# Small TensorE products of an attention step split into halves with 64 weight columns

## The chip, the cores and the metric

The kernel runs on one core of one Trainium2 chip. The metric is the device time of one execution in microseconds (us); less is better.

## What is computed

A block of two mixture-of-experts layers around a gated-delta-rule attention, on x of shape (4, 512, 256), all in float32:

```python
x = x + 0.5 * ffn(layernorm(x))
x = x + attn(layernorm(x))
x = x + 0.5 * ffn(layernorm(x))
```

The change touches only `attn`. It has 16 groups of heads (one q/k head and two v heads of 128 each) and 4 batch entries. For each pair of (batch, group): project to q, k, two v and two z; causal convolution with 4 taps and silu; then for each v head and chunk of tokens

```python
M    = strictly_lower(k_beta @ k.T * decay)
T    = inverse(I + M)                      # unit lower triangular
w    = T @ (v_beta - ... k state)          # new values
out  = q*exp(g) @ state + (q @ k.T * decay) @ w
state = state * exp(g_last) + k.T @ w
```

then the rms norm of the output, the gate with silu(z), and the output projection, added to x. The kernel works in chunks of 128 tokens, so `T` is the inverse of a 128x128 lower triangular matrix, 8 of them per step (4 chunks, 2 heads).

## The kernel before, in words

The attention runs 64 steps (`STEPS = BATCH * HQK`), one for each batch entry and head group, as a software pipeline of three stages: body `n` does the projection, taps and silu of step `n+2` (`proj`, `tap`, `conv`, `silu`, `lengths`, `k_turn`, `gram`), the decay and the block inverses of step `n+1` (`dmat`, `decay`, `within`, `nn`, `extract`, `prep`, `spread`, `level`, `pow`), and the last merges of the inverse, the recurrence over 4 chunks and the output of step `n` (`place`, `x1`, `y1`, `x2`, `f`, `wx`, `aw`, `kq`, `gate`, `square`, `sums`, `wout`, `evict`). Each engine walks a list written out by hand, `ORDERS`, in strict order; semaphores tie the lists together. A body on TensorE begins with `dmat` and ends with `wout.3`.

**The inverse.** The eight 128x128 matrices are cut in 32x32 blocks. The diagonal blocks are inverted by five doubling levels: `level.c` is 8 products (L1342), whose weights are the 128x128 block-diagonal power `BDT[:, t, :]` and whose moving data are 32 columns (c = 0 and 4) or 64 columns (c = 1 to 3) of `PU`. ScalarE copies the power out of PSUM (`pow`, L1093), VectorE transposes it in 32x32 blocks (L1197), adds (L1199), and POOL (L1003) and VectorE (L1144) spread it over the block diagonal for the next level. Then the blocks are merged in pairs, twice. `x1` (L1348) multiplies the matrix with the even inverse blocks, `y1` (L1354) the inverse with that; this fills the 64x64 diagonal blocks. `x2` (L1359) and `f` (L1365) do the same for the lower left 64x64 block of each matrix. All four are 8 products of 128 weight columns by 64 moving columns. Between them ScalarE copies quarter blocks of 32 partitions (`x1_copy`, `y1_copy`, `yt_copy`, L1029) or halves of 64 partitions (`x2_copy` L1113, `f_copy` L1116, one instruction each), always with an output from PSUM bank 4. Only blocks of the result are used: of `x2` the lower 64 rows, of `f` the upper 64.

**The column sums.** `lengths` (L1302) and `sums` (L1400) are 8 products each of a 128-column tile of squares with one column of ones.

**The recurrence.** Per chunk `wx` (L1383) waits for the finished inverse (chunk 0, `vv_ready`, which `f_copy` raises) or for VectorE's `r`; ScalarE scales the result to `w` (L1121); `aw` (L1389, L1392, L1393) uses it; VectorE updates the state (L1224, L1228); `kq` (L1374) uses the state; VectorE forms `r` (L1217).

**Shared resources.** `level` and the merges use the same PSUM bank 4, so `level.0` of the next step waits for `f_copy`. `proj`, `v_turn`, `k_turn`, `lengths` and `wout` share banks 0 and 1. The feed-forward layers already have products with 64 weight columns, whose outputs alternate between PSUM partitions 0 to 63 and 64 to 127 (L547 and L567).

Of the kernel before, what the change touches and what calls it, by code (L numbers as in the profile page):

```python
# [13 lines left out]
P = 128  # L14
# [128 lines left out]
def ffn(nc, n, swdge, X, XNT, cst, ps, dram, x_src, out_dst, prefix):  # L143

    with ExitStack() as ctx:
# [473 lines left out]
    "POOL": """  # L619
        conv_w rows within spread.0 spread.1 qe spread.2 spread.3 gates squares spread.4 root length""".split(),  # L620
# [149 lines left out]
def attention(nc, X, XNT, cst, ps, dram, x_src, out_dst):  # L770

    with ExitStack() as ctx:
        def sb(name, shape, dt=F32):
            return ctx.enter_context(nc.sbuf_tensor("attn_" + name, shape, dt))
# [42 lines left out]
        X2 = sb("low_2", [P, (HC + 1) * 2 * BLK])  # L817
# [25 lines left out]
        WORK = ps[:, 4, :].rearrange("p (c i) -> p c i", c=HC)  # L843
# [111 lines left out]
        def _(pool):  # L955
            shc = [P, NC, NB, BLK]
            for t in (VV, VE, X1, WA, YN):
                pool.memset(t[:, :, :], 0.0).then_inc(tiles_zero, 1)
            pool.memset(X2[:, :], 0.0).then_inc(tiles_zero, 1)
# [61 lines left out]
        def _(act):  # L1021
# [12 lines left out]
            def body(n, p):  # L1034
                m, s, o = n + 1, n + 2, 1 - p
                for name, c, heads in parts(n, ACT_ORDER):
# [64 lines left out]
                    elif name == "x1_copy":  # L1101
                        act.wait_ge(x1_done, n + 1)
                        quads(X1, WORK, [(1, 0, 1, 0), (3, 1, 3, 1)]).then_inc(x1_copied, 1)
                    elif name == "y1_copy":
                        act.wait_ge(y1_done, n + 1)
                        quads(WA, WORK, [(1, 0, 1, 0)], -1.0)
                        quads(YN, WORK, [(1, 0, 1, 0), (3, 0, 3, 1)], -1.0).then_inc(y1_copied, 1)
# [3 lines left out]
                    elif name == "x2_copy":  # L1111
                        act.wait_ge(x2_done, n + 1)
                        nc.scalar.activation(X2[P // 2:P, 0:HC * 2 * BLK], ps[P // 2:P, 4, :], ACT.Copy).then_inc(x2_copied, 1)  # L1113
                    elif name == "f_copy":
                        act.wait_ge(f_done, n + 1)
                        nc.scalar.activation(VV[0:P // 2, :, P // 2:P], WORK[0:P // 2, :, :], ACT.Copy, scale=-1.0  # L1116
# [383 lines left out]
```

## Time and profile before

| | |
|---|---|
| median of 3 runs | 4067.36 us (4059.93 to 4075.06) |
| profiled execution, its own time | 4054.88 us |
| its span, first to last instruction | 4053.0 us |
| mean granted TensorE clock | 0.902 of 2.4 GHz |
| PE (matmul) busy | 3572.4 us, 88% |
| PEld (weight load) busy | 2882.9 us, 71% |
| DVE busy | 2382.7 us, 59% |
| ACT busy | 1827.0 us, 45% |
| POOL busy | 1357.2 us, 33% |

A float32 product shows in the profile as two weight loads (PEld) and two matmuls (PE); these pairs are called passes below. The duration printed for a matmul reaches to its modelled end and overlaps the next one, so what a group of products takes is read from start to start of neighbouring groups. The attention's loop lies between about 200 and 3850 us of the span. Windows are in us from the start of the span; the granted clock is 1.00 at 2.4 GHz and 0.50 at 1.2 GHz.

### The profile page before, as it was taken

How to read it: one execution, taken by the hardware profiler on the slowest of the kernel's cores; microseconds unless marked ns; L12 is line 12 of the kernel's file. 1: busy time of each engine (PE TensorE's matmuls, PEld its weight loads, DVE VectorE, ACT ScalarE, POOL GpSimd, SP SyncE). 2: the span in 40 equal slices, each digit the busy share in tenths (PEclk: the TensorE clock that was granted, in tenths of full speed). 3: DMA queues.
4: the chain of work that ended last, by engine and by line, in shares of the span. 5: the costliest groups of instructions: out<-in, count | busy, mean ns of one | idle time of the engine just before them, and what ended most of it. 6: DMA issues, size and time to landing. Idle time of an engine off the chain costs nothing. (4 is left out here: it accounts for less than half of the span.)

```text
span 4053.0 us, 63292 instructions
## 1 busy us (share of the span) xinstructions
PE 3572.4 (88%) x21232; PEld 2882.9 (71%) x21232; DVE 2382.7 (59%) x4984; ACT 1827.0 (45%) x4163; POOL 1357.2 (33%) x1263
## 2 busy tenths in 40 slices
PE   5628999999999999999999999999999999999765
PEld 3425777777777777777777777777777777777643
DVE  5455656666666566666656666656565666665345
ACT  2114555454455444544455544445554544544121
POOL 2503333333333333333333333323333333333123
PEclk8858999899999899999989999989999999998687
DMA  7710000000000000000000000000000000000186
GB/s 274 258 72 26 27 31 31 29 30 30 25 31 31 26 31 31 28 31 23 31 26 31 31 31 28 31 23 31 26 31 31 31 28 26 29 31 18 54 298 234
DMA packets 65770, 219.54 MB, mean 54 GB/s; under 512 B 11969, under 2 KB 21185, under 8 KB 65729
## 3 DMA queue, kind: packets, MB, share of 16 engines
q1 hardware_dynamic: 59584, 200.14, 14.4%
q0 software_dynamic: 6144, 18.88, 1.5%
q8 instruction: 22, 0.36, 0.0%
q14 instruction: 20, 0.16, 0.0%
HBM read 177.83 MB, written 41.16 MB: 54 GB/s over the span
## 5 line engine op out<-in xcount | busy, mean ns | idle before, releaser
L1003 POOL TENSOR_TENSOR attn_pow_blocks<-attn_pow_t,c_bd 128x512 f32<-128x512 f32 x320 | 443.7, 1386 | 1305.3 <-DVE attn_pow_t L1197 954.7
L1288 PE MATMUL ps<-xn_t,attn_w_qkvz 128*128 (+1 forms) x1536 | 747.6, 610 | 19.2 <-DMA attn_w_qkvz<-in_w_qkvz 16.8
L1342 PE MATMUL ps<-attn_pow_inv,attn_pow_blocks 128*128 128x64 f32 (+1 forms) x5120 | 686.2, 290 | 42.8 <-DVE attn_pow_blocks L1144 42.8
L1342 PEld LDWEIGHTS ps<-attn_pow_inv,attn_pow_blocks 128*128 128x128 f32 x5120 | 659.1, 208 | 59.0 <-DVE attn_pow_blocks L1144 50.9
L1173 DVE SCALAR_TENSOR_TENSOR attn_conv_out<-ps,attn_conv_w,attn_conv_out 128x511 f32<-128x511 f32 (+2 forms) x768 | 572.6, 746 | 105.9 <-ACT attn_conv_out L1044 87.8
L1144 DVE TENSOR_TENSOR attn_pow_blocks<-attn_pow_t,c_bd 128x512 f32<-128x512 f32 x320 | 476.1, 1488 | 2.2
L1121 ACT ACTIVATE attn_w<-ps,attn_c 128x128 f32<-128x128 f32 x512 | 175.0, 366 | 623.7 <-PE ps L1383 623.3
L1288 PEld LDWEIGHTS ps<-xn_t,attn_w_qkvz 128*128 128x128 f32 x1536 | 267.4, 194 | 213.2 <-issue 207.3
L1249 DVE SCALAR_TENSOR_TENSOR x<-ps,attn_out_rms,x 128x256 f32 (+1 forms) x512 | 235.9, 482 | 271.6 <-PE ps L1410 265.2
L1410 PE MATMUL ps<-attn_w_out,attn_out_gated 128*128 128x256 f32 x1024 | 357.5, 511 | 2.4 <-DVE x L1249 2.4
L1410 PEld LDWEIGHTS ps<-attn_w_out,attn_out_gated 128*128 128x128 f32 x1024 | 261.4, 263 | 51.4 <-issue 3.8
L994 POOL TENSOR_TENSOR attn_n_full<-attn_decay,c_strict 128x128 f32<-128x128 f32 x64 | 29.2, 457 | 764.9 <-issue 761.5
L1208 DVE STREAM_TRANSPOSE attn_inv_low_t<-attn_inv_low 128x256 f32<-128x256 f32 x64 | 28.5, 446 | 362.3 <-ACT attn_inv_low L1029 362.3
L1389 PE MATMUL ps<-attn_w,attn_k_tok 128*128 128x128 f32 x768 | 172.0, 307 | 43.3 <-ACT attn_w L1121 43.1
L1393 PE MATMUL ps<-attn_attn_t,attn_w 128*128 128x128 f32 x1024 | 205.7, 284 | 0.0
L1093 ACT ACTIVATE attn_pow_inv<-ps 128x256 f32<-128x256 f32 x256 | 97.4, 381 | 225.7 <-PE ps L1342 225.7
L1029 ACT ACTIVATE attn_inverse<-attn_pow_inv 32x256 f32<-32x256 f32 x256 | 105.9, 414 | 206.3 <-DVE attn_pow_t L1205 204.1
L1383 PE MATMUL ps<-attn_r,attn_inverse 128*128 128x128 f32 x768 | 131.5, 294 | 75.8 <-DVE attn_r L1217 75.8
L1044 ACT ACTIVATE attn_conv_out<-ps,attn_conv_w 128x512 f32<-128x512 f32 x256 | 175.2, 684 | 49.3 <-PE ps L1288 47.7
L1383 PEld LDWEIGHTS ps<-attn_r,attn_inverse 128*128 128x128 f32 x768 | 109.3, 192 | 118.4 <-DVE attn_r L1217 88.7
L1217 DVE SCALAR_TENSOR_TENSOR attn_r<-ps,attn_scalars,attn_v_tok 128x128 f32<-128x128 f32 x384 | 122.3, 345 | 119.6 <-PE ps L1374 114.8
L1066 ACT ACTIVATE attn_k_tok<-ps,attn_scalars 128x128 f32<-128x128 f32 x512 | 139.3, 383 | 98.4 <-PE ps L1295 98.4
(235 smaller groups left out, 6711.8 us busy)
## 6 DMA issues: line engine op xcount, KB each, us to landing
attn_w_qkvz<-in_w_qkvz SPq DMA_DIRECT2D x64, 768.0 KB, 4.3
attn_decay_rows<-decay_rows SPq DMA_DIRECT2D x64, 512.0 KB, 3.7
chosen_rows<-ffn_gx SPq DMA_DIRECT2D x16, 1536.0 KB, 19.3
ffn_gu_w<-in_gate_up SPq DMA_DIRECT2D x32, 768.0 KB, 6.9
ffn_gu_w<-chosen_rows SPq DMA_DIRECT2D x32, 768.0 KB, 7.2
attn_w_out<-in_w_out SPq DMA_DIRECT2D x64, 256.0 KB, 2.6
ffn_dn_w<-in_down SPq DMA_DIRECT2D x32, 384.0 KB, 9.0
token_rows<-ffn_xn_and_weights SPq DMA_DIRECT2D x2, 2048.0 KB, 20.4
```

What stands on the lines that cost most here:

```text
L1003: pool.tensor_tensor(BDT[:, 0:NC, :].rearrange("p c (b i) -> p c b i", b=NB), bc(PT[:, 0:NC, :].unsqueeze(2), shc), bc(cst["bd"][:, :].rea ...
L1044: nc.scalar.activation(Y[:, c, :], ps[:, b, :], ACT.Copy, scale=cw[:, c * TAPS + 3:c * TAPS + 4]).then_inc(tap3, 1)
L1121: nc.scalar.activation(WS[h][:, :], wx(h), ACT.Copy, scale=cc[p][:, c, h:h + 1]).then_inc(w_ready[h], 1)
L1144: nc.vector.tensor_tensor(BDT[:, NC:HC, :].rearrange("p c (b i) -> p c b i", b=NB), bc(PT[:, NC:HC, :].unsqueeze(2), shc), bc(cst["bd"][:, ...
L1173: ins = nc.vector.scalar_tensor_tensor(out=Y[:, c, k:], in0=ps[:, b, 0:SEQ - k], scalar=cw[:, w:w + 1], in1=Y[:, c, k:], op0=ALU.mult, op1 ...
L1249: ins = nc.vector.scalar_tensor_tensor(out=xt, in0=ps[:, b, h * D:(h + 1) * D], scalar=rs[:, h, t:t + 1], in1=xt, op0=ALU.mult, op1=ALU.add)
L1288: last = nc.tensor.matmul(ps[:, b, :], W[:, a, c * P:(c + 1) * P], XNT[:, a, bass.ds((s // HQK) * SEQ, SEQ)], start=a == 0, stop=a == DH - 1)
L1342: last = nc.tensor.matmul(LEVEL[:, lo:hi, t, :], BDT[:, t, :], PU[:, lo:hi, t, :], start=True, stop=True)
L1383: nc.tensor.matmul(wx(h), VV[:, h * NC + c, :], R[h][:, :] if c else VS[p][:, h, 0, :], start=True, stop=True).then_inc(wx_done[h], 1)
L1389: nc.tensor.matmul(ks(h), KT[p][:, h, c, :], WS[h][:, :], start=True, stop=True)
L1393: nc.tensor.matmul(o_ps(h, c), WS[h][:, :], AT[p][:, h, c, :], start=c == 0, stop=True).then_inc(aw_done[h], 1)
L1410: last = nc.tensor.matmul(ps[:, b, h * D:(h + 1) * D], OT[:, h, c * P:(c + 1) * P], WO[:, h, :], start=True, stop=True)
```

## The change

Each product of `level`, `x1`, `y1`, `lengths` and `sums` becomes two, with weight columns 0 to 63 and 64 to 127, whose outputs go to PSUM partitions 0 to 63 and 64 to 127. In `x1` and `y1` each half also has only 32 moving columns, the block that it needs. `x2` and `f` stay at 8 products, but with 64 weight columns each; consecutive matrices go to the lower and the upper half of the partitions. Their copies on ScalarE (`x2_copy`, `f_copy`) become two instructions, one per half. The orders of all four engines are written anew.

```diff
 ORDERS = {
     "PE": """
-        dmat.a x1 v_turn dmat.b y1 proj.0 x2 f proj.1 wx.0.b wx.0.a aw.0.b aw.0.a level.0 kq.1.a kq.1.b proj.2
-        wx.1.b wx.1.a level.1 aw.1.a aw.1.b proj.3 kq.2.a kq.2.b wx.2.a wx.2.b aw.2.b aw.2.a kq.3.b kq.3.a
-        level.2 wx.3.b wx.3.a proj.4 aw.3.a aw.3.b level.3 proj.5 sums k_turn lengths level.4 wout.0 wout.1 gram
+        dmat.a x1 v_turn dmat.b y1 proj.0 x2 proj.1 f wx.0.b wx.0.a aw.0.b aw.0.a level.0 kq.1.a kq.1.b proj.2
+        wx.1.a wx.1.b aw.1.a aw.1.b level.1 kq.2.b kq.2.a proj.3 wx.2.b wx.2.a aw.2.b aw.2.a kq.3.b kq.3.a
+        level.2 wx.3.b wx.3.a proj.4 aw.3.b aw.3.a proj.5 level.3 sums k_turn lengths level.4 wout.0 wout.1 gram
         wout.2 wout.3""".split(),
     "ACT": """
-        place_t place decay.a x1_copy v_scale decay.b y1_copy yt_copy x2_copy tap.0 extract f_copy wx.0.b wx.0.a
-        pow.0 tap.1 wx.1.a tap.2 wx.1.b pow.1 square.0 tap.3 wx.2.b wx.2.a wx.3.a pow.2 wx.3.b silu square.1
+        place place_t decay.a x1_copy decay.b v_scale y1_copy tap.0 x2_copy yt_copy extract f_copy wx.0.b wx.0.a
+        tap.1 pow.0 wx.1.a tap.2 wx.1.b square.0 pow.1 wx.2.b wx.2.a tap.3 pow.2 wx.3.a wx.3.b silu square.1
         pow.3 silu_z k_copy""".split(),
     "DVE": """
-        y1_turn nn conv.0 prep aw.0.a aw.0.b kq.1.a kq.1.b level.0 conv.1 aw.1.a gate.0 aw.1.b level.1 kq.2.a
-        kq.2.b conv.2 aw.2.b aw.2.a kq.3.b kq.3.a conv.3 level.2 attn gate.1 level.3 rs lengths level.4 evict.0
+        nn y1_turn conv.0 prep aw.0.b aw.0.a conv.1 kq.1.a kq.1.b level.0 aw.1.a gate.0 aw.1.b conv.2 kq.2.b
+        kq.2.a level.1 aw.2.b aw.2.a kq.3.a kq.3.b conv.3 level.2 gate.1 level.3 rs lengths attn level.4 evict.0
         evict.1""".split(),
     "POOL": """
-        conv_w rows within spread.0 spread.1 qe spread.2 spread.3 gates squares spread.4 root length""".split(),
+        conv_w rows within spread.0 qe spread.1 spread.2 spread.3 gates squares spread.4 root length""".split(),
 }
...
+        LOW = ps[:, 4, 0:HC * BLK].rearrange("p (c i) -> p c i", c=HC)
+        PAIR = ps[:, 4, 0:HC * BLK].rearrange("p (c i) -> p c i", c=HC // 2)
+        HALF = (slice(0, P // 2), slice(P // 2, P))
...
                     elif name == "x2_copy":
                         act.wait_ge(x2_done, n + 1)
-                        nc.scalar.activation(X2[P // 2:P, 0:HC * 2 * BLK], ps[P // 2:P, 4, :], ACT.Copy).then_inc(x2_copied, 1)
+                        for g in range(2):
+                            last = nc.scalar.activation(X2[HALF[1], g::2, :], PAIR[HALF[g], :, :], ACT.Copy)
+                        last.then_inc(x2_copied, 1)
...
                             for t in range(h * NC, (h + 1) * NC):
-                                last = nc.tensor.matmul(LEVEL[:, lo:hi, t, :], BDT[:, t, :], PU[:, lo:hi, t, :],
-                                                        start=True, stop=True)
+                                for g in range(2):
+                                    last = nc.tensor.matmul(LEVEL[HALF[g], lo:hi, t, :], BDT[:, t, HALF[g]], PU[:, lo:hi, t, :],
+                                                            start=True, stop=True)
...
                         for t in range(HC):
-                            last = nc.tensor.matmul(WORK[:, t, :], NF[p][:, t, :], VE[:, t, :], start=True, stop=True)
+                            for g in range(2):
+                                last = nc.tensor.matmul(LOW[HALF[g], t, :], NF[p][:, t, HALF[g]],
+                                                        VE[:, t, g * BLK:(g + 1) * BLK], start=True, stop=True)
...
                         for t in range(HC):
-                            last = nc.tensor.matmul(WORK[:, t, :], NF[p][:, t, :], WA[:, t, :], start=True, stop=True)
+                            last = nc.tensor.matmul(PAIR[HALF[t % 2], t // 2, :], NF[p][:, t, HALF[1]], WA[:, t, :], start=True, stop=True)
...
                             for t in range(NC):
-                                last = nc.tensor.matmul(SUMS[:, h * NC + t:h * NC + t + 1], OSQ[:, h, t * P:(t + 1) * P],
-                                                        cst["ones"][:, 0:1], start=True, stop=True)
+                                for g in range(2):
+                                    last = nc.tensor.matmul(SUMS[HALF[g], h * NC + t:h * NC + t + 1],
+                                                            OSQ[:, h, t * P + g * P // 2:t * P + (g + 1) * P // 2],
+                                                            cst["ones"][:, 0:1], start=True, stop=True)
```

`y1` is changed like `x1`, `f` like `x2`, `f_copy` like `x2_copy`, and `lengths` like `sums`.

## Rows read from the trace of the kernel before

**Rows 1.** The page: span, and busy time (share of the span) xinstructions.
```profile
span 4053.0 us, 63292 instructions
PE 3572.4 (88%) x21232; PEld 2882.9 (71%) x21232; DVE 2382.7 (59%) x4984; ACT 1827.0 (45%) x4163; POOL 1357.2 (33%) x1263
```
**Rows 2.** Stretches: us, busy (x) by engine, PEclk, DMA share, GB/s.
```profile
1000.00:2000.00 1000.00, 943.70 (x5721) 773.39 (x5721) 610.13 (x1236) 503.16 (x1135) 346.94 (x317) 0.94 0.09 29
2000.00:3000.00 1000.00, 941.93 (x5701) 770.51 (x5700) 616.04 (x1249) 496.82 (x1124) 345.25 (x313) 0.94 0.09 29
...
1986.09:2039.43 53.34, 50.27 (x309) 41.15 (x310) 33.05 (x67) 27.02 (x61) 18.09 (x17) 0.95 0.09 29
...
2034.76:2038.17 3.41, 3.41 (x34) 3.41 (x33) 0.75 (x5) 2.18 (x8) 2.35 (x2) 1.00 0.50 205
...
2038.17:2045.00 6.83, 6.83 (x21) 5.75 (x21) 2.71 (x6) 4.22 (x9) 2.46 (x4) 0.50 0.00 0
```
**Rows 3.** PE in order of time: start, us, group [idle before <-releaser].
```profile
1986.09 3.76 PE L1410 MATMUL ps<-attn_w_out,attn_out_gated 128*128 128x256 f32 x8
...
1997.80 1.90 PE L1354 MATMUL ps<-attn_low,attn_inverse 128*128 128x64 f32 x16
1999.53 1.94 PE L1288 MATMUL ps<-xn_t,attn_w_qkvz 128*128 x4
2001.30 1.89 PE L1359 MATMUL ps<-attn_inv,attn_n_full 128*128 128x64 f32 x16
2003.88 2.00 PE L1365 MATMUL ps<-attn_inverse,attn_low 128*128 128x64 f32 x16 [0.68 <-ACT attn_low L1113]
2005.71 1.94 PE L1288 MATMUL ps<-xn_t,attn_w_qkvz 128*128 x4
2007.48 0.61 PE L1383 MATMUL ps<-attn_v_tok,attn_inverse 128*128 128x128 f32 x4
...
2009.32 1.92 PE L1342 MATMUL ps<-attn_pow_inv,attn_pow_blocks 128*128 128x32 f32 x16
2011.08 0.69 PE L1374 MATMUL ps<-attn_state,attn_silu_out 128*128 128x128 f32 x4
...
2020.40 0.75 PE L1383 MATMUL ps<-attn_r,attn_inverse 128*128 128x128 f32 x4 [1.18 <-DVE attn_r L1217]
...
2033.16 1.84 PE L1400 MATMUL ps<-c_ones,attn_out_squares 128*128 128x1 f32 x16
2034.86 0.63 PE L1295 MATMUL ps<-c_ident,attn_silu_out 128*128 128x128 f32 x4
```
**Rows 4.** The same view in the second feed-forward layer, products with 64 weight columns.
```profile
3916.53 1.52 PE L547 MATMUL ps<-ffn_gu_w,ffn_gxt 128*64 128x192 f32 x16 [0.29 <-ACT ffn_gxt L338]
3917.88 1.04 PE L567 MATMUL ps<-ffn_dn_w,ffn_ex_hidden_t 96*64 96x256 f32 x8
```
**Rows 5.** The same at the end of its last 64-column group, then that window's groups.
```profile
3999.88 0.39 PE L567 MATMUL ps<-ffn_dn_w,ffn_ex_hidden_t 96*64 96x256 f32 x2
4000.19 2.55 PE L585 MATMUL ps<-ffn_sd_w,ffn_sh_hidden 128*128 128x256 f32 x10
...
L585 PE MATMUL ps<-ffn_sd_w,ffn_sh_hidden 128*128 128x256 f32 x1 | 0.5, 483 | 0.0
L567 PE MATMUL ps<-ffn_dn_w,ffn_ex_hidden_t 96*64 96x256 f32 x2 | 0.4, 379 | 0.0
```
**Rows 6.** ACT in order of time, in the merges.
```profile
2003.23 0.59 ACT L1113 ACTIVATE attn_low<-ps 64x512 f32<-64x512 f32 x1 [1.12 <-PE ps L1359]
2003.85 0.69 ACT L1044 ACTIVATE attn_conv_out<-ps,attn_conv_w 128x512 f32<-128x512 f32 x1
2004.44 1.67 ACT L1029 ACTIVATE attn_pow_inv<-attn_n_full 32x256 f32<-32x256 f32 x4
```
**Rows 7.** A group of ACT by shape, and one row of DVE in order of time.
```profile
L1093 ACT ACTIVATE attn_pow_inv<-ps 128x256 f32<-128x256 f32 x4 | 1.5, 381 | 3.3 <-PE ps L1342 3.3
...
2001.16 2.12 DVE L1183 SCALAR_TENSOR_TENSOR attn_n_full<-ps,attn_c,attn_n_full 128x128 f32<-128x128 f32 x8
```

More of the change, by code:

```diff
@@ L956, in _ @@
             shc = [P, NC, NB, BLK]
-            for t in (VV, VE, X1, WA, YN):
+            for t in (VV, VE, X1, WA, YN, X2):
                 pool.memset(t[:, :, :], 0.0).then_inc(tiles_zero, 1)
-            pool.memset(X2[:, :], 0.0).then_inc(tiles_zero, 1)
             pool.wait_ge(small_in, 32)
@@ L1112, in body @@
                         act.wait_ge(x2_done, n + 1)
[L1113 removed]
+                        for g in range(2):
+                            last = nc.scalar.activation(X2[HALF[1], g::2, :], PAIR[HALF[g], :, :], ACT.Copy)
+                        last.then_inc(x2_copied, 1)
                     elif name == "f_copy":
                         act.wait_ge(f_done, n + 1)
[L1116 to L1117 removed]
+                        for g in range(2):
+                            last = nc.scalar.activation(VV[HALF[0], g::2, HALF[1]], PAIR[HALF[g], :, :], ACT.Copy, scale=-1.0)
+                        last.then_inc(vv_ready, 1)
                     elif name == "wx":
@@ L1301, in body @@
                             for t in range(NC):
-                                last = nc.tensor.matmul(ps[:, 1, NC * k + t:NC * k + t + 1], SQ[:, k, t * P:(t + 1) * P],
-                                                        cst["ones"][:, 0:1], start=True, stop=True)
+                                for g in range(2):
+                                    last = nc.tensor.matmul(ps[HALF[g], 1, NC * k + t:NC * k + t + 1],
+                                                            SQ[:, k, t * P + g * P // 2:t * P + (g + 1) * P // 2],
+                                                            cst["ones"][:, 0:1], start=True, stop=True)
                         last.then_inc(bank_full[1], 1)
@@ L1347, in body @@
                         for t in range(HC):
-                            last = nc.tensor.matmul(WORK[:, t, :], NF[p][:, t, :], VE[:, t, :], start=True, stop=True)
+                            for g in range(2):
+                                last = nc.tensor.matmul(LOW[HALF[g], t, :], NF[p][:, t, HALF[g]],
+                                                        VE[:, t, g * BLK:(g + 1) * BLK], start=True, stop=True)
                         last.then_inc(x1_done, 1)
@@ L1353, in body @@
                         for t in range(HC):
-                            last = nc.tensor.matmul(WORK[:, t, :], VV[:, t, :], X1[:, t, :], start=True, stop=True)
+                            for g in range(2):
+                                last = nc.tensor.matmul(LOW[HALF[g], t, :], VV[:, t, HALF[g]],
+                                                        X1[:, t, g * BLK:(g + 1) * BLK], start=True, stop=True)
                         last.then_inc(y1_done, 1)
@@ L1364, in body @@
                         for t in range(HC):
-                            last = nc.tensor.matmul(WORK[:, t, :], X2[:, t * 2 * BLK:t * 2 * BLK + P], VV[:, t, P // 2:P],
+                            last = nc.tensor.matmul(PAIR[HALF[t % 2], t // 2, :], X2[:, t, :], VV[:, t, HALF[1]],
                                                     start=True, stop=True)
@@ L1399, in body @@
                             for t in range(NC):
-                                last = nc.tensor.matmul(SUMS[:, h * NC + t:h * NC + t + 1], OSQ[:, h, t * P:(t + 1) * P],
-                                                        cst["ones"][:, 0:1], start=True, stop=True)
+                                for g in range(2):
+                                    last = nc.tensor.matmul(SUMS[HALF[g], h * NC + t:h * NC + t + 1],
+                                                            OSQ[:, h, t * P + g * P // 2:t * P + (g + 1) * P // 2],
+                                                            cst["ones"][:, 0:1], start=True, stop=True)
                         last.then_inc(sums_done, 1)
```

10 lines of the change are left out of this document (4 added, 6 removed).

## The prediction

> **What bounds the kernel now.** I read the page first: PE is busy 88% of the span, the others 59% and less [rows 1]. Then the stretches: inside the attention loop PE is busy 94%, VectorE 61%, ScalarE 50% [rows 2]. One step is the time from one output projection to the next, 1986.09 to 2039.43, 53.34 us, with PE busy for 50.27 [rows 2, 3]. So TensorE sets the pace, with 3.07 us of waits per step by the page, the largest in the row before the third `wx` (1.18 us) and before `f` (0.68 us) [rows 3]. Then the timeline of PE, for what a small product costs. `y1` runs from 1997.80 to the start of the next group at 1999.53: 16 passes in 1.73 us, 0.108 us each, with 64 moving columns. `sums` has one moving column and takes the same: 16 passes from 2033.16 to 2034.86, 0.106 us [rows 3]. A projection pass moves 512 columns in 0.43 us (4 passes, 2005.71 to 2007.48, 1.77 us for the group), 0.84 ns per column, so 64 columns need only 54 ns [rows 3]. These groups are thus not bound by what they move but by something that each pass pays in full: the load of 128 weight columns. The granted clock is at its upper level except once or twice per step: in 2034.76 to 2038.17, with `lengths` and `sums` running, it is 1.00, and from 2038.17 to 2045.00 it is 0.50 [rows 2].
>
> **What 64 columns cost.** The trace has them in the second feed-forward layer. L547's 16 passes move 192 columns each, which at 0.84 ns is 161 ns; one after another they would take 2.6 us. They take 1.35 us (3916.53 to 3917.88), so passes on the lower and on the upper partitions run side by side, a pair in 0.17 us, the time of one [rows 4]. I take from this that two halves with 64 columns overlap in the attention too. What a pair then costs there is not shown, since 192 moving columns hide the load. From below it is bound by the 54 ns of 64 moving columns; from above by what rows 4 show without question, two passes at 84 ns (1.35/16) each, 169 ns. I take 57 ns, half of the 0.108 us plus a little, as a load of half as many columns should take half the time; it is nearer the lower end because the pair in rows 4 cost what its moving columns cost and no more.
>
> **The sum for one step**, on PE:
> - *Removed.* 11 groups of 16 passes (5 `level`, 4 merges, `sums`, `lengths`): 11 x 1.74 = 19.1 us. *Put in their place:* 9 groups of 16 pairs at 57 ns, 0.91 each, 8.2 us; `x2` and `f` have 8 products of 64 columns, 8 pairs each, 2 x 0.46 = 0.9 us. Net -10.0 us. If a pair costs 54 ns, -10.5; at 169 ns, 160 pairs take 27.0 us, +7.9.
> - *Going in and out of 64 columns.* Rows 5 show the way out: after the last pair of L567 (256 moving columns, due to be done after 0.215 us) the next group begins at 0.31, 0.1 late, and its first pass takes 483 ns where its like takes 379, since its load could not be hidden: 0.2 us. The way in isn't shown without a wait; by analogy the same 0.1 and an unhidden load of half the size, 0.15 us; bounds are 0 and 0.2. The new order has nine such stretches (x1, y1, x2, f, level.0 to level.2, then level.3 with sums, and lengths with level.4): 9 x 0.35 = 3.2 us, less 0.2 for the way out of `f`, which lies in a wait anyway: +3.0. At the bounds 1.6 and 3.4.
> - The Trainium skill, page "TensorEngine Tiling (Array Packing)", section "Key Properties", says that a change of the tiling mode drains TensorE, and that tiles load and multiply in parallel. By that rule the nine stretches must be paid; it gives no price, and without it the sum would be 3.0 us lower. The trace agrees on both counts [rows 4, 5].
> - *Waits at f and wx.0.* `f` waits for `x2_copy`, 0.68 us now [rows 3]; in the new order `proj.1` (1.77 us) lies between, which covers two copies of 64x256 (0.38 us each, by the copy of the same 256 columns, instead of 0.59) [rows 6, 7]. But `f` now stands directly before `wx.0`, which needs `f_copy`, and this is queued on ScalarE behind `yt_copy` (0.84) and `extract` (1.67) [rows 6]. Counted from the start of `x1`: x1 to 1.1, v_turn, dmat.b to 3.0; decay.b until 3.8 and v_scale until 5.4 come before `y1_copy`, which ends at 6.5; x2 to 7.2; x2_copy to 8.2, yt_copy to 9.0, extract 9.0 to 10.7 (its input `nn`, 2.12 us of VectorE, is there at 7.1 [rows 7]), f_copy to 11.4. PE is through with `proj.1` at 9.1 and with `f` at 9.7: it waits 1.8 us. Net +1.1. So the stretch from x1 to wx.0 shrinks from 13.2 to 11.5 us only, of the 4.4 us and the wait that its four merges give back.
> - *Other waits.* Shorter `level` groups cover less of VectorE's and ScalarE's work between `aw`, `kq` and `wx`. Following the new lists the same way through the rest of the step I find about as much waiting as now before kq.2, wx.2 and kq.3 (0.7, 0.4, 0.9) plus 0.2: +0.2. VectorE's load of 33.05 us and ScalarE's 27.02 (+0.34 for the two split copies) [rows 2] stay well below the new step; they hide behind PE as long as it is over some 40 us. The `attn` moved behind `lengths` on VectorE and POOL's `qe` ahead of `spread.1` are hidden by `wout`, and by `wx.1` and `aw.1.a`; without that cover 1.2 us and 2.4 us.
> - *Clock.* A 6.83 us stretch at half clock costs up to 3.4 us [rows 2]; mean 0.94 is about 3 us per step. The stretch with few moving columns gets shorter, the waits get longer: I leave it, +0.3.
>
> Sum: -10.0 + 3.0 + 1.1 + 0.2 + 0.3 = -5.4 us per step, a step of 47.9. Times 64 steps -346 us: 4054.9 (the profiled execution's own time) becomes 3709. The median of the runs shown is 0.3% above it, so 3720.
>
> **The rivals.**
> 1. *The chains take over (16%).* POOL, VectorE and ScalarE between the levels, and the recurrence, don't follow; PE waits 2 to 4 us more per step. For it: the wait at wx.0 that I find; VectorE's 33.05 us has fixed places in its list. Against: it has 20 us to spare. Time: 3720 + 64 x 2 to 4 = 3850 to 3980.
> 2. *Waits and clock come out well (12%).* The low-activity stretch after `proj.5` falls from about 5.7 us (three groups and `k_turn`) to 4 and the clock no longer drops: -3 us per step, 3530.
> 3. *The halves don't overlap here (5%).* Both halves of a product read the same moving columns at the same place, which L547's pairs did not. Then a pair costs 2 x 57 ns, 160 pairs 18.2 us: -0.9 and the other terms' 4.6 are +3.7 us per step, 4300: slower.
> 4. *A floor per pass (7%): slower.* Each pass has a cost that doesn't shrink with its columns (its place in TensorE's stream of instructions). The change takes the passes of a step from 16 x 11 to 320. The mechanism decides from 91 ns for a pair on: there 160 pairs take 14.5 us, which with the 4.6 of the other terms makes up the 19.1 removed. With the 84 ns per pass of rows 4 taken as such a floor: +7.9 + 4.6 = +12.5 us per step, 4870; with half the distance, a pair in 113 ns, 4300. Against it: the 84 ns are explained by the moving columns alone.
>
> The Trainium skill, page "TensorE: Matmul & The Clock Gate", section "Wait — 56ns, not 53.3ns?", gives such a floor, 25 ns per matmul start, or 62 ns when the sequencer's microcode issues them. By the first nothing changes; by the second a pair costs 124 ns and the time would be about 4410. No row shows either.
>
> **How the numbers follow.** Forecast 60%, 3720, its own range 3620 to 3820 (in-and-out cost between 0.2 and 0.4 per stretch is 2 us per step, the pair between 54 and 65 ns is 1.3). Rival 1 16%, rival 2 12%, rival 3 5%, rival 4 7%. The range 3520 to 3930 takes in the forecast, rival 2's better half and rival 1's nearer half. About 0.5% is what a measurement of this kernel can tell from no change. Faster by more: 0.60 + 0.16 + 0.12 = 0.88, less 0.02 for a rival 1 that eats all: 0.86. Same 0.02, slower 0.12.
>
> **What the profile after would show.** L1342, L1348, L1354, L1302 and L1400 with 64 columns and twice the passes, a group of 32 in about 0.9 us; x2 and f 16 passes in 0.46. 0.1 us late at each first 64-column group and 0.2 at the first 128-column group behind it. A wait of 1.8 us on PE before wx.0, ended by f_copy (L1116's successor), and none before f. A step of about 48 us. PE's busy share well below 90%. The prediction is wrong if a group of 32 takes 1.8 us or more (rivals 3 or 4), if the waits per step exceed 6 us by the page (rival 1), or if the half clock grows beyond 7 us per step.

## The result and the profile after

The changed kernel takes **3705.99 us** (median of 4 runs, 3697.64 to 3729.96), the kernel before 4063.64 on the same chip (4054.09 to 4075.06): 0.9128 of the time, 95% interval 0.9078 to 0.9178. The forecast was 3720 with a range of 3520 to 3930.

Below is the page of the changed kernel, its lines in the order of [rows 1], and of the DMA queues the one that fetches instructions (packets, MB, share).

```profile
span 3695.7 us, 81758 instructions
...
PE 3114.7 (84%) x30448; PEld 2239.4 (61%) x30448; DVE 2375.9 (64%) x4984; ACT 1841.2 (50%) x4291; POOL 1382.6 (37%) x1263
...
q8 instruction: 297, 4.87, 0.5%
```

PE has 43% more passes and 13% less busy time; the busy times of the other engines stay within 2% of what they were. The line on the queue was not on my list: before it read 22 packets and 0.36 MB.

The stretches of the changed kernel, columns as in [rows 2]. The last three are one step's wait at the loop's start, what follows it, and a stretch without waits.

```profile
1000.00:3000.00 2000.00, 1810.66 (x18490) 1310.44 (x18488) 1349.64 (x2744) 1114.32 (x2580) 783.46 (x697) 0.91 0.10 34
...
2023.26:2025.59 2.33, 0.01 (x1) 0.00 (x1) 1.36 (x3) 0.00 (x0) 0.00 (x0) 1.00 0.29 104
...
2026.00:2033.00 7.00, 7.00 (x62) 4.79 (x60) 0.00 (x0) 2.11 (x5) 0.06 (x1) 0.55 0.01 2
...
2072.00:2077.00 5.00, 5.00 (x78) 3.42 (x76) 1.43 (x4) 3.40 (x6) 0.15 (x1) 1.00 0.18 52
```

PE of the changed kernel in order of time, as in [rows 3]:

```profile
2004.94 1.15 PE L1349 MATMUL ps<-attn_pow_inv,attn_pow_blocks 128*64 128x64 f32 x32
2006.02 0.71 PE L1394 MATMUL ps<-attn_r,attn_inverse 128*128 128x128 f32 x4
...
2009.18 1.88 PE L1292 MATMUL ps<-xn_t,attn_w_qkvz 128*128 x4
2010.99 1.15 PE L1349 MATMUL ps<-attn_pow_inv,attn_pow_blocks 128*64 128x64 f32 x32
2012.08 1.10 PE L1412 MATMUL ps<-c_ones,attn_out_squares 128*64 128x1 f32 x32
2013.12 0.66 PE L1299 MATMUL ps<-c_ident,attn_silu_out 128*128 128x128 f32 x4
...
2025.59 1.12 PE L1325 MATMUL ps<-attn_gate_rows,c_below 128*128 128x512 f32 x2 [2.33 <-issue]
...
2035.77 0.69 PE L1370 MATMUL ps<-attn_inv,attn_n_full 128*64 128x64 f32 x16
2036.39 1.98 PE L1292 MATMUL ps<-xn_t,attn_w_qkvz 128*128 x4
2038.37 0.69 PE L1376 MATMUL ps<-attn_inverse,attn_low 128*64 128x64 f32 x16
2040.87 0.71 PE L1394 MATMUL ps<-attn_v_tok,attn_inverse 128*128 128x128 f32 x4 [1.81 <-ACT attn_inverse L1120]
```

A group that was 1.73 us in [rows 3] is now 32 passes in 1.04 to 1.09 us, by its start and that of the next. `f` (L1376) starts without a wait, and `wx.0` (L1394) waits 1.81 us for `f_copy`. New is a wait of 2.33 us ahead of `dmat.a` (L1325), "issue": no semaphore released it.

The waits of the changed kernel (us in total, times, longest):

```profile
PE ps L1394 <- ACT attn_inverse L1120: 114.6, 64, 1.8
PE ps L1325 <- issue: 64.8, 30, 2.6
...
PE ps L1292 <- ACT attn_v_tok L1082: 36.3, 58, 1.5
```

And ScalarE behind that wait of 1.81 us (compare [rows 6]): `extract` (L1030, x4) lies between the copies of `x2` and `f`, as the forecast's walk along the list had it.

```profile
2036.59 0.77 ACT L1115 ACTIVATE attn_low<-ps 64x256 f32<-64x256 f32 x2
...
2038.25 1.69 ACT L1030 ACTIVATE attn_pow_inv<-attn_n_full 32x256 f32<-32x256 f32 x4
2039.96 0.77 ACT L1120 ACTIVATE attn_inverse<-ps 64x256 f32<-64x256 f32 x2
```

### A step in three parts

To set kernels beside each other I split the step of each profiled execution in the same way, over 56 steps in the middle of the loop. Every pass on PE gets the time from its start to the start of the next pass. A pass of 512 columns starts 0.43 us before the next at full clock and 0.86 us at half clock, so time at half clock is counted at half when a wait is looked for. Where what comes out is over 650 ns, all but 300 ns of the pass's time counts as wait. The time of the rest that lies at a granted clock of 0.50 is "half-clock time"; half of it is what it costs. What is left is the work at full clock. Waits too short for this rule stay in the work. For whole passes the half is right (output projection: 220 ns at full clock, 444 at half); for the split passes of `level` it is somewhat too much (29.7 and 52.3 ns).

```
us per step               step   = work at   + waits + half of   (half-clock
                                   full clock          half-clock  time)
before                    54.06    47.74       2.75    3.57        (7.13)
after                     48.76    41.40       3.34    4.02        (8.04)
new_orders_only           53.58    48.24       0.74    4.60        (9.20)
old_orders                47.98    40.76       4.95    2.27        (4.54)
halves_apart              50.22    42.78       3.30    4.14        (8.27)
sums_whole                52.42    42.13       3.06    7.23       (14.47)
x2_f_only                 55.35    45.42       3.62    6.31       (12.62)
f_early                   47.87    41.37       3.44    3.07        (6.13)
filler                    47.36    43.34       1.55    2.47        (4.93)
old_front                 46.39    41.34       2.70    2.35        (4.69)
rounds_of_4               48.76    41.31       2.73    4.72        (9.45)
old_orders_rounds_of_4    46.45    40.79       4.35    1.31        (2.62)
old_orders_rounds_of_20   45.37    40.81       3.86    0.70        (1.40)
old_front_rounds_of_20    44.87    41.35       1.72    1.80        (3.60)
```

From before to after the step shrinks by 5.29 us: work -6.34, waits +0.59, clock +0.46. Times 64 that is 339 us, and the spans differ by 357.3; the rest lies in the rounds at the loop's ends, which are left out of the 56. The changed lines alone go from 19.50 to 11.51 us at full clock, -7.99; the unchanged ones from 28.24 to 29.89, +1.65. `wx` (2.53 to 3.10), `proj` (10.47 to 10.85) and `dmat` (1.72 to 1.94) have most of that.

It also matters where in the step the clock is at half. Before, it falls behind the column sums, between 33 and 36 us after the start of `f`, in 51 of the 56 steps, 5.4 us per step on average. After, that place (27 to 33 us after `f`) is down to 31 falls and 2.4 us; but the clock now also falls directly behind the wait at `wx.0`, 33 times, 3.2 us per step, and at the wait before `dmat.a`, 21 times in 28 waits, 2.4 us per step.

### The profile page after: what moved, and what is told of

It reads as the page before. It is cut to its first block and busy times, and to the rows that moved or that the text cites. A ratio compares the mean times of both kernels' runs of the same rounds, so it can differ in the third digit from the quotient of the medians.

```text
span 3695.7 us, 81758 instructions
## 1 busy us (share of the span) xinstructions
PE 3114.7 (84%) x30448; PEld 2239.4 (61%) x30448; DVE 2375.9 (64%) x4984; ACT 1841.2 (50%) x4291; POOL 1382.6 (37%) x1263
## 5 line engine op out<-in xcount | busy, mean ns | idle before, releaser
L1292 PE MATMUL ps<-xn_t,attn_w_qkvz 128*128 (+1 forms) x1536 | 767.1, 624 | 57.0 <-ACT attn_v_tok L1082 36.3
L1349 PEld LDWEIGHTS ps<-attn_pow_inv,attn_pow_blocks 128*64 128x64 f32 x10240 | 362.9, 151 | 106.9 <-issue 63.9
L1349 PE MATMUL ps<-attn_pow_inv,attn_pow_blocks 128*64 128x32 f32 (+1 forms) x10240 | 404.6, 236 | 23.6 <-DVE attn_pow_blocks L1148 23.6
L1187 DVE SCALAR_TENSOR_TENSOR attn_n_full<-ps,attn_c,attn_n_full 128x128 f32<-128x128 f32 x512 | 138.3, 343 | 396.1 <-POOL attn_n_full L997 396.1
L1423 PE MATMUL ps<-attn_w_out,attn_out_gated 128*128 128x256 f32 x1024 | 309.2, 455 | 2.4 <-DVE x L1253 2.4
L1423 PEld LDWEIGHTS ps<-attn_w_out,attn_out_gated 128*128 128x128 f32 x1024 | 227.2, 228 | 43.9 <-issue 3.7
L1325 PE MATMUL ps<-attn_gate_rows,c_below 128*128 128x512 f32 x256 | 160.7, 715 | 64.8 <-issue 64.8
L1075 ACT ACTIVATE attn_decay<-ps 128x512 f32<-128x512 f32 x128 | 76.4, 597 | 261.4 <-PE ps L1325 261.1
L1201 DVE STREAM_TRANSPOSE attn_pow_t<-attn_pow_inv 128x256 f32<-128x256 f32 x256 | 112.0, 437 | 111.2 <-ACT attn_pow_inv L1094 111.2
L1400 PEld LDWEIGHTS ps<-attn_w,attn_k_tok 128*128 128x128 f32 x768 | 128.9, 210 | 85.5 <-ACT attn_w L1125 79.9
L1011 POOL TENSOR_TENSOR attn_q_decayed<-attn_decay_rows,attn_silu_out 128x1024 f32<-128x1024 f32 x64 | 179.5, 2805 | 0.0
```

What stands on the lines that cost most here:

```text
L1011: pool.tensor_tensor(QE[o][:, :, :], EGB[:, :, :], bc(S[o][:, Q, :].unsqueeze(1), [P, 2, SEQ]), ALU.mult).then_inc(qe_ready, 1)
L1292: last = nc.tensor.matmul(ps[:, b, :], W[:, a, c * P:(c + 1) * P], XNT[:, a, bass.ds((s // HQK) * SEQ, SEQ)], start=a == 0, stop=a == DH - 1)
L1349: last = nc.tensor.matmul(LEVEL[HALF[g], lo:hi, t, :], BDT[:, t, HALF[g]], PU[:, lo:hi, t, :], start=True, stop=True)
L1400: nc.tensor.matmul(ks(h), KT[p][:, h, c, :], WS[h][:, :], start=True, stop=True)
L1423: last = nc.tensor.matmul(ps[:, b, h * D:(h + 1) * D], OT[:, h, c * P:(c + 1) * P], WO[:, h, :], start=True, stop=True)
```

## The experiments

My theory: a pass of these small products costs the load of its weight columns, two passes whose columns lie in different halves overlap, and the time follows from that, from the waits that the new orders leave and from the clock. The rivals: the halves don't overlap; most of the gain comes from the orders. All kernels ran beside the kernel before on the same chip; the table has their medians. Kernels that ran on different chips are best compared by their ratios.

```
kernel                     us        before    ratio   interval
old_orders                 3652.52   4054.5    0.9015  0.8981 to 0.9048
new_orders_only            4017.85   4054.5    0.9897  0.9864 to 0.993
halves_apart               3802.46   4054.5    0.9389  0.9327 to 0.9452
sums_whole                 3982.54   4054.5    0.9836  0.978  to 0.9893
x2_f_only                  4144.3    4055.83   1.0219  1.0184 to 1.0253
f_early                    3625.73   4055.83   0.8928  0.8884 to 0.8971
rounds_of_4                3680.44   4055.83   0.9047  0.8996 to 0.9099
old_orders_rounds_of_4     3563.94   4055.83   0.8783  0.8743 to 0.8823
filler                     3594.91   4066.52   0.8848  0.8812 to 0.8884
old_front                  3560.49   4066.52   0.8774  0.8737 to 0.8811
old_orders_rounds_of_20    3507.63   4066.52   0.8634  0.86   to 0.8669
old_front_rounds_of_20     3451.33   4065.44   0.8482  0.8438 to 0.8527
```

### Products or orders

**old_orders** is the changed kernel with the four `ORDERS` lists of before; **new_orders_only** is the kernel before with the four new lists (both sides of the diff of `ORDERS` ahead, exchanged).

> The changed kernel's halved products with the four engine orders of the kernel before. Theory (the halved products carry the gain, the new orders little): the stretches in and out of 64 columns and the pairs stay, f stands before proj.1 again, so a wait of about 0.9 us before f returns and the 1.8 us before wx.0 go; step 48 to 50 us, time 3700 to 3800. Rival (the new orders carry a large part of the gain, since the waits of the shorter groups only fit them): step 51 us or more, time above 3850.

> The kernel before with the new orders alone, all products whole. Theory: TensorE is as busy as before, and the new order puts 1.1 us more of waits per step at wx.0; time 4070 to 4150. Rival (the orders are better by themselves): under 4000.

The products alone give 9.9%, more than I had expected; the orders alone give 1.0%, where I had expected a loss; and together they give less (8.7%) than the products alone. The new orders take 2.0 us of waits out of the step before, and 1.6 out of the step with the split products, but each time half-clock time comes in their place: +2.1 and +3.5 us, of which half is lost, and the work grows by 0.5 and 0.6. So on the split products the orders add nothing to the gain. The rival falls.

### Do the halves overlap, and how

**halves_apart** sends all lower halves of a `level` head first, then all upper ones.

```diff
-                            for t in range(h * NC, (h + 1) * NC):
-                                for g in range(2):
+                            for g in range(2):
+                                for t in range(h * NC, (h + 1) * NC):
```

> The changed kernel, in which each level does the lower halves of four products first and then their upper halves. Theory (a pass overlaps only with a neighbour on the other half of the partitions): 32 passes at 58 ns one after another, 1.9 us a level instead of 1.06, +0.85 us for each of five levels, +4.2 us per step, time 3950 to 3990. Rival (TensorE keeps a queue per half and overlaps them anyway, or two halves on the same moving data hold each other up already): no difference from the changed kernel, 3706 within 1%.

PE in order of time, of halves_apart, a `level` group and the next:

```profile
2002.42 1.54 PE L1349 MATMUL ps<-attn_pow_inv,attn_pow_blocks 128*64 128x64 f32 x32
2003.89 0.71 PE L1385 MATMUL ps<-attn_state,attn_silu_out 128*128 128x128 f32 x4
```

The same 32 passes take 1.47 us instead of 1.08, and the work of a step grows by 1.38 us, 1.17 in the five levels and most of the rest in `sums` behind `level.3`. Order alone costs that, so the halves do overlap when they alternate. But I had expected some 1.9 us for the group, as without any overlap (32 x 58 ns), and a median of 3950 to 3990: that missed. The single starts in the trace show why. Where passes of one half run alone they start 58 ns apart, whereas in the changed kernel they start in twos, 7 ns and then 52 ns apart. Here such twos appear in the middle of the group as well, although four products (eight passes) of one half follow each other in the program: the other half's passes start early. At the end of `level.3`, whose last passes are all of the upper half, passes of the next group, `sums`, start between them:

```profile
2015.91 1.37 PE L1349 MATMUL ps<-attn_pow_inv,attn_pow_blocks 128*64 128x64 f32 x29
2017.06 0.22 PE L1412 MATMUL ps<-c_ones,attn_out_squares 128*64 128x1 f32 x1
2017.11 0.22 PE L1349 MATMUL ps<-attn_pow_inv,attn_pow_blocks 128*64 128x64 f32 x1
```

### Where the sums' share goes

**sums_whole** has `lengths` and `sums` as they were, with 128 weight columns.

```diff
-                                for g in range(2):
-                                    last = nc.tensor.matmul(SUMS[HALF[g], h * NC + t:h * NC + t + 1],
-                                                            OSQ[:, h, t * P + g * P // 2:t * P + (g + 1) * P // 2],
-                                                            cst["ones"][:, 0:1], start=True, stop=True)
+                                last = nc.tensor.matmul(SUMS[:, h * NC + t:h * NC + t + 1], OSQ[:, h, t * P:(t + 1) * P],
+                                                        cst["ones"][:, 0:1], start=True, stop=True)
... (lengths in the same way)
```

> The changed kernel with lengths and sums as whole products of 128 weight columns again: 64 passes fewer in a loop body of two steps. The changed kernel shows a new wait of 2.3 us without a releaser on TensorE at the first product of every second step, and 275 more packets on the instruction queue. Theory 1 (the loop body of TensorE has become too long to be kept, and is fetched again in every round; 64 passes fewer don't bring it under the limit): the wait stays, the two groups cost 0.7 us each more and save one way out, time 3770 to 3800. Theory 2 (they do bring it under the limit): the wait and the packets go, and 1.2 us per step come back, time 3700 to 3730. Rival (the wait is a data or clock effect, not fetching): packets go but the wait stays, or the reverse.

It missed by some 200 us. Its four runs spread from 3928.33 to 4007.61 us, and the profiled one, which the step above is split from, is the shortest. Stretches and waits of sums_whole:

```profile
1000.00:3000.00 2000.00, 1841.22 (x16000) 1379.08 (x16000) 1266.01 (x2559) 1041.25 (x2410) 729.59 (x650) 0.86 0.09 30
...
PE ps L1323 <- issue: 47.1, 14, 4.0
```

The work is only 0.73 us per step more than in the changed kernel (the two groups take 3.51 us whole and 2.37 split), and the waits are 0.28 shorter. What costs is the half-clock time, 14.47 us per step instead of 8.04: +3.21 of the +3.66. So of the 231 us between the two profiled executions (3928.33 and 3697.64) nearly nine tenths are the clock's. The half-clock time grows behind the sums, from 2.4 to 6.6 us per step, but also behind the wait at `wx.0`, half a step away from the sums, from 3.2 to 6.4. Which property of the whole groups lowers the clock isn't shown; the passes with one moving column last as long as others and move least.

**x2_f_only** is the kernel before with only `x2`, `f` and their copies changed.

```diff
-                            last = nc.tensor.matmul(WORK[:, t, :], NF[p][:, t, :], WA[:, t, :], start=True, stop=True)
+                            last = nc.tensor.matmul(PAIR[HALF[t % 2], t // 2, :], NF[p][:, t, HALF[1]], WA[:, t, :], start=True, stop=True)
... (f and the two copies as in the changed kernel)
```

> The kernel before, its orders and whole products, with only x2 and f on 64 weight columns, and their copies in two. Theory (a pair of passes costs 58 ns wherever it stands): two groups of 16 passes shrink from 1.74 to 0.47 us plus 0.2 for the way in and out, the two copies cost 0.2 more on ScalarE, of which the one before f is waited for: -1.9 us per step, time 3920 to 3950. Rival (the freed time on TensorE goes into its waits on the other engines): over 4000.

The expectation of 3920 to 3950 missed: it is 2.2% slower than before, though the products do what was expected. PE of x2_f_only in order of time, then its stretches:

```profile
2041.93 0.69 PE L1364 MATMUL ps<-attn_inv,attn_n_full 128*64 128x64 f32 x16
2043.49 0.69 PE L1370 MATMUL ps<-attn_inverse,attn_low 128*64 128x64 f32 x16 [0.88 <-ACT attn_low L1116]
2044.11 1.99 PE L1293 MATMUL ps<-xn_t,attn_w_qkvz 128*128 x4
2046.66 0.71 PE L1388 MATMUL ps<-attn_v_tok,attn_inverse 128*128 128x128 f32 x4 [0.56 <-ACT attn_inverse L1121]
```

```profile
1000.00:3000.00 2000.00, 1859.84 (x11150) 1485.17 (x11145) 1197.79 (x2427) 990.36 (x2282) 676.59 (x615) 0.89 0.09 28
...
2026.00:2031.00 5.00, 5.00 (x13) 4.01 (x14) 2.38 (x6) 3.65 (x9) 1.20 (x2) 0.50 0.00 0
```

From `x2` to `wx.0` it takes 4.73 us, before 6.18 [rows 3]. The work falls by 2.32 us per step. The waits take back 0.87 and the half-clock time, 12.62 us instead of 7.13, another 2.74; the sum is +1.29. A step with 2.3 us less work is longer. 4.75 us of the half-clock time lie 15 to 20 us after the start of `f`, in 48 of 56 steps, where the kernel before has 0.24 in 4. The place is directly behind the third `wx`, which waits 1.18 us for VectorE in both kernels [rows 3]: the same wait, and only now does the clock fall behind it. Why isn't shown.

### The wait at wx.0

Three kernels leave the changed products and change what stands around `f`. **f_early** swaps `f` and `proj.1` on PE, as in the old list. **filler** puts two products of 512 columns between `f` and `wx.0` whose output nobody reads; it leaves nothing out. **old_front** takes the old lists of PE, ScalarE and VectorE as far as `wx.0`, the new ones behind.

```diff
 f_early, "PE":
-        ... x2 proj.1 f wx.0.b wx.0.a ...
+        ... x2 f proj.1 wx.0.b wx.0.a ...
 filler, "PE" the name "filler" between f and wx.0.b, and:
+                    elif name == "filler":
...
+                        for _ in range(2):
+                            nc.tensor.matmul(ps[:, 5, :], cst["below"][:, :], XNT[:, 0, 0:SEQ], start=True, stop=True)
 old_front, "PE" as f_early, and "ACT", then "DVE":
-        place place_t decay.a x1_copy decay.b v_scale y1_copy tap.0 x2_copy yt_copy extract f_copy ...
+        place_t place decay.a x1_copy v_scale decay.b y1_copy yt_copy x2_copy tap.0 extract f_copy ...
-        nn y1_turn ...
+        y1_turn nn ...
```

> The changed kernel with only f moved back before proj.1 on TensorE. Theory (what the order of f costs is the wait it makes): the 1.8 us before wx.0 shrink to the part that proj.1 does not cover, about 0.1 us, and a wait of 1 to 1.5 us before f comes up, for x2_copy and yt_copy behind tap.0 on ScalarE; net 0.3 to 0.8 us per step less, time 3650 to 3690, and fewer falls of the clock after it. Rival (a wait of the same length is only moved): 3706 within 0.5%.

> The changed kernel with work added that nothing uses: between f and wx.0, where TensorE waits 1.8 us for f_copy, two products of 512 moving columns into a free PSUM bank, 4 passes, 1.72 us. Theory (a wait on TensorE costs more than its length, since the clock falls after it): the wait is filled, wx.0 starts at the same time, the falls of the clock after it (36 of 85 in the trace of the changed kernel) go, time 3640 to 3690 in spite of 64 x 1.72 us of more work. Rival (the clock falls for what comes before, and the filler is at best free): 3706 or up to 20 us more.

> The changed kernel with the orders of the kernel before up to wx.0 on TensorE, ScalarE and VectorE, and the new ones behind it. Theory (what the new orders lose, they lose before wx.0: f_copy and y1_turn stand late): below the 3652 of all old orders, 3600 to 3640, since the new orders alone gained 1% on the kernel before. Rival (the loss is spread over the step): 3650 to 3700.

PE of filler in order of time, and its stretches:

```profile
2040.30 0.69 PE L1376 MATMUL ps<-attn_inverse,attn_low 128*64 128x64 f32 x16
2040.92 1.98 PE L1383 MATMUL ps<-xn_t,c_below 128*128 128x512 f32 x4
2042.80 0.71 PE L1399 MATMUL ps<-attn_v_tok,attn_inverse 128*128 128x128 f32 x4
```

```profile
1000.00:3000.00 2000.00, 1879.45 (x19231) 1328.95 (x19231) 1388.66 (x2829) 1149.76 (x2660) 807.51 (x716) 0.95 0.11 35
```

The useless work of 1.88 us per step takes exactly the place of the wait, and the kernel is 3.1% faster than the changed one (0.8848 to 0.9128), some 110 us, more than was expected. Work +1.94, waits -1.79, clock -1.56. Where the clock comes from can be read from where it falls to 0.50. In the changed kernel it does so in 33 of 56 steps between 2.6 and 4.4 us after the start of `f`, which is directly behind the wait (`wx.0` starts 2.5 us after `f`), and lasts 3.2 us per step on average there. In filler it never falls there, and what it does behind the sums and at the jump back is as in the changed kernel (31 and 21 falls in both). So a wait of 1.8 us cost its own length and another 1.6 us through the clock behind it.

f_early gains too (3625.73), with a wait that has only moved. Its line in the waits:

```profile
PE ps L1376 <- ACT attn_inverse L1030: 121.9, 64, 1.9
```

Its waits are as long as the changed kernel's (+0.10 us per step); its half-clock time is 1.91 us shorter, which is worth 0.95. Here too the clock falls behind the wait, in 36 steps from 0 to 1.5 us after the start of `f`, but comes back sooner: 2.2 us per step instead of 3.2. So it isn't the sum of the waits alone that sets the clock's cost but also what stands around each. Why it comes back sooner there these runs don't settle. old_front does both, shorter waits (-0.64) and less half clock (-1.68, it never falls behind `wx.0`): 3560.49, better than all new lists (3705.99) and than all old ones (3652.52). The new lists lose ahead of `wx.0` and gain behind it.

### The jump back

Each engine's loop has two steps in a round. The wait "issue" before `dmat.a` comes 30 times, once for each jump back to the loop's start. **rounds_of_4** gives PE's loop four steps per round, the rest as in the changed kernel; **old_orders_rounds_of_4**, **old_orders_rounds_of_20** and **old_front_rounds_of_20** do it with the lists named, the last two with 20 steps per round (2 jumps).

```diff
...
+            rounds = (STEPS - 2) // 4
+            with eng.Fori(0, rounds) as j:
+                for p in range(4):
+                    body(4 * j + p, p % 2)
+            for n in range(4 * rounds, STEPS):
+                body(n, n % 2)
...
-            bodies(pe, body)
+            bodies4(pe, body)
```

> The changed kernel with TensorE's loop in 15 rounds of four steps and four steps written out behind, instead of 31 rounds of two. Theory (the 2.3 us without a releaser belong to the jump back to a body that is fetched again): the waits come once in four steps, 15 instead of 30, at the same length, while the packets on the instruction queue stay near 300; 35 us saved by waiting and some 10 to 20 by the clock, time 3645 to 3680. Rival (they belong to every so many instructions fetched, wherever they stand): as many waits as before, somewhere in the body, time 3706 within 0.5%.

> The halved products with the orders of the kernel before and TensorE's loop in rounds of four steps. Theory (the two effects add up): 3652 less 35 to 50, 3600 to 3620. Rival (in this order the wait at the jump back lies in TensorE's slack): 3652 within 0.5%.

> Halved products, orders of the kernel before, TensorE's loop in 3 rounds of twenty steps and the rest written out. Theory (each jump back costs some 2.5 us and some clock): 3 jumps instead of 15, 3564 less 20 to 40, 3525 to 3545. Rival (fetching a long stretch of instructions has a cost of its own, without jumps too): 3564 or more.

> The halved products, the old orders up to wx.0 and the new ones behind it, and TensorE's loop in rounds of twenty steps. Theory (the gains add up: the old front gives 3560, the rounds of twenty took 145 us off the old orders, 3652 to 3508): 3410 to 3450, the fastest here. Rival (both gains are partly the same clock falls, avoided once): 3480 to 3510.

The line of this wait in rounds_of_4, to be set beside 64.8 us and 30 times:

```profile
PE ps L1335 <- issue: 24.3, 14, 2.6
```

The wait goes with the jumps. On the changed kernel the gain is lost again in the profiled execution, the longest of the four: waits -0.61 us per step, half-clock time +1.41, which costs 0.70; the median is 26 us lower, and the intervals overlap. The clock falls less at the jumps (0.4 us of half-clock time per step instead of 2.4) but more behind `wx.0` (5.0 instead of 3.2) and behind the sums (4.0 instead of 2.4). With the old lists both fall together, by 0.60 us of waits and 0.96 of clock for four steps a round, and 1.09 and 1.57 for twenty: 3652.52, 3563.94, 3507.63, each time more than was expected. In old_orders the clock falls at every one of the 28 jumps among the 56 steps, 3.35 us per step; with twenty steps a round there are 2 jumps and 0.18 us. The queue that fetches instructions has 22 packets before, 297 in every two-step kernel with all products split, 280 with four steps in a round, 253 with 20, and 152 in sums_whole, whose round is shorter and which waits 14 times, not 30. So with 20 steps nearly as much is fetched as with two, and it is the jump that waits. The loop before is shorter still and has no such wait. So the split itself brought this wait; that it is the number of PE's instructions in a round that decides is argued from these four lengths, not shown by a run that changes it alone.

**old_front_rounds_of_20** is the fastest, 3451.33 us: 0.8482 of the kernel before, and 7% below the changed one. The longer rounds took 145 us off the old lists (3652.52 to 3507.63) and 109 off this one (3560.49 to 3451.33), so the two gains add up in large part. Its cores line and stretches:

```profile
core 0: 3454.6 us, clock 0.924
...
1000.00:3000.00 2000.00, 1870.03 (x20117) 1358.64 (x20116) 1452.62 (x2987) 1200.79 (x2807) 850.06 (x756) 0.96 0.12 36
```

## Why the prediction was right

The step was forecast to shrink by 5.4 us and shrank by 5.3. (Its length, forecast 47.9, was counted down from one step of 53.34 us; the mean of 56 is 54.06 before and 48.76 after.) By its own terms:

- **A pair in 57 ns: right.** The two lines below are of the changed kernel, by shape, 64 moving columns each: `x2`, 16 passes a step, lasts 0.69 us, a `level` group with 32 passes 1.15 (above). The difference is 8 pairs in 0.46 us, 57.5 ns. That it is the load of the weight columns and not what moves shows in `sums`: with one moving column instead of 64 its 32 passes take 1.04 us. The row that decided it in the forecast was that of the feed-forward layer [rows 4].

```profile
L1370 PE MATMUL ps<-attn_inv,attn_n_full 128*64 128x64 f32 x1024 | 44.5, 230 | 3.4 <-ACT attn_inv_low L1030 3.4
L1349 PE MATMUL ps<-attn_pow_inv,attn_pow_blocks 128*64 128x64 f32 x6144 | 221.3, 225 | 2.8 <-DVE attn_pow_blocks L1148 2.8
```

- Passes thus start every 29 ns on average, and rival 4's floor doesn't hold here. The Trainium skill (page "TensorE: Matmul & The Clock Gate", section "Wait — 56ns, not 53.3ns?") has 62 ns per matmul where microcode issues them, and otherwise starts that are never less than about 25 ns apart. The trace agrees with the second only in the mean: single starts, on alternating halves, are 7 and 52 ns apart; the 62 ns don't hold here. Rival 3 falls by halves_apart.
- **In and out of 64 columns: right in size.** Forecast +3.0, and with it -7.0 for the work. In the table the work fell by 6.34, but it holds the short waits. By the idle time of PE in the page's view (2000 us of the loop less 943.70 and 941.93 busy before [rows 2], less 1810.66 after) the waits are 3.09 us per step before and 4.62 after, +1.53; with 0.46 for the clock, -7.28 is left for the work. 160 pairs at 57.5 ns are 9.2 us where 19.50 were, so the way in and out has +3.0, 0.34 for each of nine stretches; 0.35 was taken. By the changed lines alone it is 0.26, and with all that the other lines gained 0.44. Single places show it: `proj.1` between `x2` and `f` takes 1.98 us (2036.39 to 2038.37), before 1.77 [rows 3]; `level.3` and `sums` in one stretch take 2.13 us for 32 pairs, 0.29 over 32 x 57.5 ns. This agrees with the Trainium skill (page "TensorEngine Tiling (Array Packing)", section "Key Properties"): changing the tiling mode drains the engine. (The 379 ns that the forecast gives for a later pass after the way out is the row of L567 in [rows 5]; the passes of L585 itself take 382 ns on average, so nothing changes.)
- **The waits at f and wx.0: right to a tenth.** No wait at `f`; 114.6 us in 64 waits at `wx.0`, 1.79 each, forecast 1.8. The stretch from `x1` to `wx.0`, forecast to shrink from 13.2 to 11.5 us, takes 11.7 where it lies at full clock (36 of 57 times): ScalarE's list sets its end, as the walk had it.
- **Other waits: right in sum, wrong in kind.** Forecast +0.2. All waits together grew by 1.53 us by the page, against 1.3 forecast. But the third `wx` no longer waits 1.18 us, and in its place came two that the forecast had not: 64.8 us in 30 waits at the jump back, 1.0 us per step, and 36.3 us before `proj.0` for a copy of ScalarE, 0.6. A list-by-list walk can find the second; the first is in no list.
- **Clock: +0.3 forecast, +0.46 measured; right in size, by luck.** The forecast named both parts, a shorter stretch with few moving columns and longer waits, but put no size to either. They are large: behind the sums the half-clock time fell from 5.4 to 2.4 us per step (what rival 2 hoped for), and at the two new waits 5.6 us came up. Falls at other places went too (1.8 us), and the +0.9 us of half-clock time that is left was not reckoned from these parts; in the variants the term runs from 0.70 to 7.23 us per step. One of the forecast's own signs of being wrong, half clock beyond 7 us per step, did in fact come (8.04); it was set too close, since the kernel before has 7.13 on average.
- **The range.** Rival 2 (clock and waits come out well, 3530) didn't come by itself; old_front_rounds_of_20, with both, is at 3451. Rival 1 needed waits of 2 to 4 us over the forecast's +1.3; they were 0.2 over it, 4.62 us per step, under the 6 that would have spoken for it.

## What to carry to other kernels

Small float32 products whose weights fill 128 columns pay for the load: split in alternating halves of 64 columns they take a little over half as long, with 1 to 64 moving columns alike, if the groups are long enough for a third of a microsecond per stretch. After such a split count the instructions in a loop's round and look for "issue" waits at its start. Then split the step into work, waits and half-clock time before judging an order: here the same products ran in 3706 or 3451 us by the orders and the loop's length, and a step with less work and hardly longer waits was slower than before, by the clock (x2_f_only).

## What the hardware showed that I had not expected

- A loop of PE with more instructions waits at each jump back 2.2 us on average (64.8 us in 30), up to 2.6, up to 4.0 in sums_whole (14 waits), with more packets in the instruction queue (297 instead of 22), though its body is straight and always the same; and the granted clock falls at 21 of 28 such waits.
- Useless work in a wait of TensorE made the kernel 3% faster, of which 3.1 us less half-clock time per step (1.6 us) is the only term left, since its work took the wait's place.
- Removing work can lengthen a step: 2.3 us less work, 5.5 us more half-clock time (x2_f_only); and whole column sums cost 3.2 us per step through the clock against 0.7 through their work (sums_whole).
- Passes on different halves overlap in part even when four products of one half follow each other: 1.47 us for 32 passes, where alternating halves took 1.08 and 32 starts 58 ns apart would be 1.86; passes of a later group even start before the last ones of the group ahead of it.
